# A 72-row window for each chunk of edges, and a ring of four groups of gathered rows, in a graph layer with a routed feed-forward

## The chip, the core and the metric

The kernel runs on one core of one Trainium2 chip. The metric is the device time of one execution in microseconds (us). Before the change three runs took 771.39, 772.2 and 776.62 us, median 772.2 us. The engines are called by the profile's names: PE is TensorE's matmul and PEld its weight load, DVE is VectorE, ACT is ScalarE, POOL is GpSimd, SP is SyncE.

## The reference

Everything is float32. There are 3125 nodes of 256 features and 50,000 edges, sorted by their destination.

```
h   = layernorm(x)                                  # no affine part
x   = x + segment_sum(edge_weight * (h @ w_nbr)[src], dst) + h @ w_own + bias
t   = layernorm(layernorm(x))                       # the block's own norm comes on top of the outer one
logits = layernorm(x) @ Wr + br;  p = softmax;  the two best of 8 experts, weights renormalised
e(t) = gelu((t * ln_g + ln_b) @ W1[e] + b1[e]) @ W2[e] + b2[e]      # 256 -> 1024 -> 256
x   = x + sum over the two experts of weight * e(t)
```

Since the destinations are sorted, 128 consecutive edges (a chunk) touch about 8 nodes, and 8 chunks (a group) about 64.

## The kernel before, in words

**Tiles, groups, chunks.** The nodes, with 32 empty rows ahead, make 25 tiles of 128 rows (NT). The edges make 392 chunks of 128, in 49 groups of CG = 8 (NG). Group g adds to the 128 node rows that begin at row 64 g, so that neighbouring groups overlap by half; a tile is complete when its two groups and the overlaps of its neighbours are in.

**The sum over edges.** For each chunk, POOL issues one indirect DMA (L315, `gather`) that fetches 128 source rows of 256 features from the normalised table `tab` into a slot of the ring `G`. The ring has RING = 3 groups, 24 slots. DVE makes a one-hot matrix `S` (L509): for each edge a row of 128 columns with the edge's weight in the column of its destination. PE multiplies: for each half of the features, G's 128 columns are the stationary operand and S's 128 columns move (L991). A float32 matmul is recorded as two MATMUL instructions, so a group makes 8 x 2 x 2 = 32. The result is the group's sum, features by 128 nodes, in one of two PSUM banks; `add_group` on DVE (L586, L589) adds its halves to the tiles' sums.

**The first three groups** are gathered from raw `x` before the table exists, and are normalised in place (L489 to L499 on DVE, L890 on ACT).

**A stage** is one tile i of the main loop on each engine. PE's order from i = 5 on (`SOON`): first half of group 2i; transposes of tile i-1 (L1015); second half of group 2i; router logits of tile i-1 (L1024); one row tile of the experts brought in and transposed (L1043); second expert layer of the tile before (L1072); ranks (L1033, L1034); first expert layer (L1056); group 2i+1; the second layer again; the products with `w_own` and `w_nbr` for tile i (L1003, L1007); the first layer of the stage's second expert tile. In stages 1 to 4 the logits stand ahead of the group's second half, and in stages 0 to 2 there are no expert tiles. After stage 23 come group 48, tile 24, and the expert tiles that are left, with no gather any more.

**POOL's order in an iteration i:** gathers of the first half of group 2i; two scatters of a routed tile's rows to the experts' buckets (L359, `to_buckets(i - 2)`, which waits for DVE's `place_i` and ACT's `zrow` of that tile); gathers of the second half of group 2i; an add of an expert tile's output into `out` (L371, `add_rows`); eight gathers of group 2i+1; another add. A gather of group g waits until PE has finished group g - RING (L347). The engines run their own queues in program order; nothing is reordered but by these waits.

**The one-hots** of groups 2i+2 and 2i+3 stand between the small dependent steps of the routing on DVE (`one_hot(hots, k)`); in stages 0 to 4 they stand in one block after `add_group(2 * i)` (L763). The first three groups' stand in the raw part (L519).

**SP** loads the expert weights of each tile (L225) and its rows from the buckets (L235); the rows of expert tile 0 wait for the scatters of tiles 0 and 1.

**The guard.** A count on DVE and PE at the start (L441 to L447, L947) finds whether each edge's row lies inside its window. If one does not, every engine takes a general path with loops over all edges (the `If(bad)` blocks). With these inputs and the window of before, the rows within a window lie between 29 and 107, of 0 to 127.

Of the kernel before, what the change touches and what calls it, by code (L numbers as in the profile page):

```python
# [5 lines left out]
P = 128  # L6
# [7 lines left out]

FRONT = 32
CG = 8
RING = 3
EPS = 1e-5
BUCKET = 4096
EDGES_A_ROW = 16  # L20
# [3 lines left out]
def gnn_moe(nc, x, src_t, dst_t, wgt_t, w_nbr, w_own, bias, Wr, br, W1x, W2, out):  # L24
# [26 lines left out]
    NTG = NT // TG  # L51
    BY_ACT = 4
    SLOTS = RING * CG
    Q = 4
    NQ = SLOTS // Q
    LEAD = 3
# [17 lines left out]
    with ctx:  # L74
# [14 lines left out]
        wx = sb("wx", NW * WX)  # L89
        xg_stage = [wx[:, k * TG * D:(k + 1) * TG * D] for k in range(NTG)]  # L90
        G = sb("G", SLOTS * D)
        S = sb("S", SLOTS * P)
        xs = sb("xs", NT * D)
        hid_t = sb("hid_t", 2 * KH * P)
        dst_row, inside = hid_t[:, 0:NCH], hid_t[:, NCH:2 * NCH]
# [18 lines left out]
        pad = sb("pad", ROW)  # L114

        stat, mv = sb("stat", 2 * TG * 6), sb("mv", NT * 2)
        stat_r, mv_r = sb("stat_r", CG * 6), sb("mv_r", SLOTS * 2)
        rstd_r, nmr_r = sb("rstd_r", SLOTS), sb("nmr_r", SLOTS)
        rstd, nmr_x = sb("rstd", NT), sb("nmr_x", NT)
        own_t, xn_t = sb("own_t", KD * P), sb("xn_t", 2 * D)  # L120
        agg = sb("agg", 3 * KD * P)
# [164 lines left out]
        def _(pool):  # L286
# [14 lines left out]
                          allow_small_or_imprecise_dtypes=True).then_inc(consts_ready, 1)  # L301

            iota(iota_f[:, :], [[1, P]], 0, 0)
            iota(rel_base[:, :], [[-(P // 2), NG], [0, CG]], FRONT, 0)
            iota(iota_e[:, :], [[0, 2], [1, E]], 0, 0)
            iota(bucket_at[:, :], [[BUCKET, E]], P, 0)
            iota(node_id[:, :], [[P, NT]], 0, 1)
# [8 lines left out]
                                        in_offset=bass.IndirectOffsetOnAxis(ap=at, axis=0)).then_inc(done, 16)  # L316

            pool.wait_ge(idx_ready, 1)
            for c in range(SLOTS):
                gather(G[:, c * D:(c + 1) * D], idx[:, c:c + 1], gathered[c // Q], x)  # L320
            pool.wait_ge(xn_out, 16 * NTG)
            pool.wait_ge(bad_ready, 1)
            bad = pool.value_load(bad_i[0:1, 0:1], min_val=0, max_val=1)
            with pool.If(bad):
                pool.wait_ge(raw_ready, RING)
                with pool.Fori(0, NT) as w:
                    with pool.Fori(0, NG) as g:
                        pool.wait_ge(r_done, w * NG + g + 1)
                        pool.tensor_copy(r_stage[:, :], idx[:, ds(g * CG, CG)]).then_inc(r_staged, 1)
                        pool.wait_ge(r_staged, w * NG + g + 1)  # L330
                        pool.sem_inc(carried, 1)
                        for k in range(CG):
                            gather(G[:, k * D:(k + 1) * D], r_stage[:, k:k + 1], r_gathered[k])
                    pool.wait_ge(r_added, w * NG + NG + 1)
                    pool.sem_inc(carried, 1)
                    pool.dma_start(sums[ds(w * P, P), :], y[:, 0:D]).then_inc(r_out, 16)
                pool.wait_ge(r_out, 16 * NT)
                pool.wait_ge(r_tab, 1)
                pool.dma_start(tab, sums).then_inc(r_out, 16)
                pool.wait_ge(r_out, 16 * NT + 16)  # L340
                for c in range(SLOTS):
                    gather(G[:, c * D:(c + 1) * D], idx[:, c:c + 1], r_again)
                pool.sem_inc(carried, 1)

# [70 lines left out]
        def _(dve):  # L415
# [25 lines left out]
            n = step(dve.tensor_tensor(rel[:, :], dst_sb[:, :], rel_base[:, :], ALU.add))  # L441
            after(n)
            step(dve.tensor_scalar(inside, rel[:, :], 0.0, None, ALU.is_ge))
            after(step(dve.tensor_scalar(dst_row, rel[:, :], float(P), None, ALU.is_lt)))
            after(step(dve.tensor_tensor(inside, inside, dst_row, ALU.mult)))
            after(step(dve.tensor_reduce(n_bad[:, 0:1], inside, AX.X, ALU.add)))
            dve.tensor_scalar(n_bad[:, 1:2], n_bad[:, 0:1], -1.0, float(NCH), ALU.mult, ALU.add).then_inc(edge_tables, 1)  # L447
# [54 lines left out]
            def one_hot(g, k):  # L502
                c = g * CG + k
                if g >= NG:
                    return
                s = c % SLOTS
                if k == 0 and g >= RING:
                    dve.wait_ge(group_done, g - RING + 1)
                last = dve.tensor_scalar(S[:, s * P:(s + 1) * P], iota_f[:, :], rel[:, c:c + 1], wgt_sb[:, c:c + 1],  # L509
                                         ALU.is_equal, ALU.mult)  # L510
                if k == CG - 1:
                    last.then_inc(s_ready, 1)

            dve.wait_ge(wgt_in, 16)
            for g in range(RING):
                if g:
                    dve.wait_ge(raw_stat, g)
                raw_stats(g)
                for k in range(CG):  # L519
                    if k == 2:  # L520
                        raw_scales(g)
                    one_hot(g, k)
# [2 lines left out]
            bad = dve.value_load(bad_i[0:1, 0:1], min_val=0, max_val=1)  # L525
            with dve.If(bad):
                acc = y[:, 0:D]
                dve.wait_ge(s_ready, RING)
                dve.memset(acc, 0.0).then_inc(r_clear, 1)
                dve.sem_inc(r_added, 1)  # L530
                with dve.Fori(0, NT) as w:
                    with dve.Fori(0, NG) as g:
                        dve.wait_ge(r_done, w * NG + g + 1)
                        dve.wait_ge(r_clear, w + 1)
                        for k in range(CG):
                            last = dve.tensor_scalar(S[:, k * P:(k + 1) * P], iota_f[:, :],
                                                     dst_row[:, ds(g * CG + k, 1)], wgt_sb[:, ds(g * CG + k, 1)],
                                                     ALU.is_equal, ALU.mult)
                        last.then_inc(r_s, 1)
                        dve.wait_ge(r_done, w * NG + g + 2)  # L540
                        dve.wait_ge(r_added, w * NG + g + 1)
                        dve.tensor_tensor(acc, acc, ps_x[:, 0, 0:D], ALU.add).then_inc(r_added, 1)
                    dve.wait_ge(r_out, 16 * w + 16)
                    dve.sem_inc(carried, 1)
                    dve.tensor_scalar(dst_row, dst_row, float(-P), None, ALU.add)
                    dve.memset(acc, 0.0).then_inc(r_clear, 1)

                dve.wait_ge(r_clear, NT + 1)
                dve.tensor_scalar(own_place_i[:, 0:1], own_place_i[:, 0:1], 4, None, ALU.arith_shift_right)
                dve.tensor_scalar(own_place_i[:, 1:2], own_place_i[:, 1:2], EDGES_A_ROW - 1, None, ALU.bitwise_and  # L550
                                  ).then_inc(r_clear, 1)
                dve.wait_ge(r_clear, NT + 2)
                dve.tensor_copy(own_place[:, :], own_place_i[:, :])
                dve.tensor_scalar(rel[:, :], rel_base[:, :], 0.0, None, ALU.mult)
                dve.tensor_scalar(wgt_sb[:, :], rel_base[:, :], 0.0, None, ALU.mult).then_inc(r_clear, 1)
                dve.wait_ge(r_clear, NT + 3)
                rel_k = rel[:, :].rearrange("p (g k) -> p g k", k=CG)
                for k in range(CG):
                    last = dve.tensor_scalar(rel_k[:, :, k], rel_k[:, :, k], own_place[:, 0:1],
                                             float(FRONT + k * (P // EDGES_A_ROW)), ALU.add, ALU.add)  # L560
                dve.tensor_scalar(wgt_sb[:, :], wgt_sb[:, :], own_place[:, 1:2], 0.0, ALU.add, ALU.is_equal
                                  ).then_inc(r_clear, 1)
                dve.wait_ge(r_clear, NT + 4)
                dve.tensor_tensor(inside, rel[:, :], rel_base[:, :], ALU.subtract).then_inc(r_clear, 1)
                dve.wait_ge(r_clear, NT + 5)
                dve.tensor_scalar(idx[:, :], inside, float(FRONT), None, ALU.add).then_inc(r_tab, 1)
                dve.wait_ge(r_tab, 1)
                for c in range(SLOTS):
                    last = dve.tensor_scalar(S[:, c * P:(c + 1) * P], iota_f[:, :], rel[:, c:c + 1], wgt_sb[:, c:c + 1],
                                             ALU.is_equal, ALU.mult)  # L570
                last.then_inc(r_s, 1)

            def add_group(g):
# [231 lines left out]
        def _(act):  # L805
# [73 lines left out]
                                   ps_h[:, j // 4, j % 4 * P:(j % 4 + 1) * P], ACT.Gelu,  # L879
                                   bias=wx[:, w * WX + AT_B1 + j:w * WX + AT_B1 + j + 1]).then_inc(m_g, 1)  # L880

            for g in range(RING):
                act.wait_ge(raw_stat, g + 1)
                act.activation(rstd_r[:, g * CG:(g + 1) * CG], mv_r[:, 2 * g * CG + 1:2 * (g + 1) * CG:2], ACT.Sqrt,
                               bias=eps_sb[:, :]).then_inc(raw_std, 1)
# [57 lines left out]
        def _(pe):  # L943
# [17 lines left out]
            with pe.If(bad):  # L961
# [9 lines left out]
                                             start=(k == 0), stop=(k == CG - 1))  # L971
                        last.then_inc(r_done, 1)
                pe.wait_ge(r_added, NT * NG + 1)
                pe.wait_ge(r_again, 16 * SLOTS)
                pe.wait_ge(r_s, NT * NG + 1)
                pe.sem_inc(carried, 1)

            def group(g, part=range(CG)):
                for k in part:
                    c = g * CG + k  # L980
                    s = c % SLOTS
                    if g < RING:
                        pe.wait_ge(raw_ready, g + 1)
                    elif c % Q == 0:
                        pe.wait_ge(gathered[c // Q % NQ], 16 * Q * (c // SLOTS + 1))
                    if k == 0:
                        pe.wait_ge(s_ready, g + 1)
                        if g >= 2:
                            pe.wait_ge(group_added, g - 1)
                    for d in range(KD):  # L990
                        last = pe.matmul(ps_agg[:, g % 2, d * P:(d + 1) * P], G[:, s * D + d * P:s * D + (d + 1) * P],  # L991
                                         S[:, s * P:(s + 1) * P], start=(k == 0 and d == 0),
                                         stop=(k == CG - 1), skip_group_check=True)
                if CG - 1 in part:
                    last.then_inc(group_done, 1)
# [189 lines left out]
```

## Time and profile before

| what | value |
|---|---|
| runs | 771.39, 772.2, 776.62 us; median 772.2 us |
| profiled execution | 770.88 us, of which the traced span is 769.0 us |
| PE busy | 677.7 us, 88% of the span; mean granted clock 0.966 of full speed |
| PEld busy | 639.8 us, 83% |
| POOL busy | 518.8 us, 67%; indirect gathers from `tab` 353.5 us in 368 |
| DVE busy | 468.7 us, 61%; one-hots 124.7 us in 392 |
| ACT busy | 249.8 us, 32% |
| group matmuls (L991) | 202.4 us in 1568 records |

The busy time of an engine is the sum over its recorded instructions. Matmuls overlap in the pipeline, so their durations are longer than the distance from one start to the next; the distance is what a stream of them takes. On POOL the about 0.30 us between two DMA issues are recorded as idle time that nothing released ("issue"). In the rows of the trace, the number in square brackets is the idle time of the engine just before the instruction, and what ended it.

### The profile page before, as it was taken

To read this page: it belongs to the slowest core of one execution; us is meant where nothing else is said; L and a number is where in the kernel's file an instruction comes from. 1 tells how busy PE (TensorE), PEld (TensorE's weight loads), DVE (VectorE), ACT (ScalarE), POOL (GpSimd) and SP (SyncE) were. 2 spreads that over 40 slices of the span, in tenths; PEclk is the share of its full clock that TensorE was granted. 3 is DMA by queue.
4 is the path that set the end of the run, shared out by engine and by line. 5 is a ranking of instruction groups with operands and counts; after the bars stand their busy time and mean duration, and the time that the engine had idled before them with its cause. 6 is when DMAs were issued, how large, how long until landed. Compare 5 with 4: busy or idle time off the path is not lost. (4 is left out here: it accounts for less than half of the span.)

```text
span 769.0 us, 15899 instructions
## 1 busy us (share of the span) xinstructions
PE 677.7 (88%) x4820; PEld 639.8 (83%) x4820; DVE 468.7 (61%) x2552; ACT 249.8 (32%) x756; POOL 518.8 (67%) x524
## 2 busy tenths in 40 slices
PE   0475789999999999998998999999899999999993
PEld 0364679899999989998898998989888898899993
DVE  7977657756766576557556655855666475776110
ACT  3841023223423233332224232223323223344341
POOL 7767756777777777777777777777777775322211
PEclk9997679999999999999999999999999999999997
DMA  9869955776677557666756675576667566576641
GB/s 289 289 238 276 401 182 173 240 210 198 202 224 240 167 179 245 222 180 186 241 175 181 232 233 171 180 246 189 173 225 238 168 179 220 141 212 211 182 139 17
DMA packets 59080, 159.47 MB, mean 207 GB/s; under 512 B 10928, under 2 KB 36784, under 8 KB 50928
## 3 DMA queue, kind: packets, MB, share of 16 engines
q1 hardware_dynamic: 29856, 93.17, 35.3%
q0 software_dynamic: 29136, 65.23, 30.9%
q8 instruction: 43, 0.70, 0.4%
q14 instruction: 45, 0.37, 0.1%
HBM read 136.80 MB, written 21.56 MB: 206 GB/s over the span
## 5 line engine op out<-in xcount | busy, mean ns | idle before, releaser
L315 POOL DMA_INDIRECT G<-tab,idx x368 | 353.5, 961 | 113.2 <-issue 110.3
L878 ACT ACTIVATE hid_t<-ps_h,wx 128x128 f32<-128x128 f32 x440 | 125.4, 368 | 340.1 <-PE ps_h L1056 340.1
L991 PE MATMUL ps_agg<-S,G 128*128 128x128 f32 x1568 | 202.4, 288 | 33.3 <-DMA G<-tab,idx 29.2
L991 PEld LDWEIGHTS ps_agg<-S,G 128*128 128x128 f32 x1568 | 193.7, 203 | 38.5 <-DMA G<-tab,idx 33.5
L1056 PE MATMUL ps_h<-xe_t,wx 128*128 128x128 f32 x1760 | 208.9, 277 | 0.3 <-ACT xe_t L866 0.3
L1056 PEld LDWEIGHTS ps_h<-xe_t,wx 128*128 128x128 f32 x1760 | 205.2, 193 | 2.1 <-issue 0.4
L1072 PE MATMUL ps_o<-w_sb,hid_t 128*128 x880 | 199.2, 379 | 0.6 <-issue 0.4
L1072 PEld LDWEIGHTS ps_o<-w_sb,hid_t 128*128 128x128 f32 x880 | 163.0, 190 | 20.9 <-issue 1.0
L371 POOL DMA_INDIRECT out<-y,y_idx x55 | 88.7, 1612 | 82.7 <-DVE y L744 59.3
L509 DVE TENSOR_SCALAR S<-iota_f,rel,wgt_sb 128x128 f32<-128x128 f32 x392 | 124.7, 361 | 0.0
L741 DVE TENSOR_TENSOR y<-ps_o,wx 128x256 f32<-128x256 f32 x55 | 23.3, 424 | 132.3 <-PE ps_o L1072 125.9
L359 POOL DMA_INDIRECT buckets<-zrow,place_i x50 | 49.7, 994 | 36.7 <-issue 18.3
L866 ACT ACTIVATE xe_t<-ps_t,wx 128x128 f32<-128x128 f32 x110 | 45.0, 470 | 86.3 <-PE ps_t L1043 86.3
L586 DVE TENSOR_TENSOR agg<-agg,ps_agg 128x128 f32<-128x128 f32 x48 | 13.7, 286 | 93.9 <-PE ps_agg L991 93.9
L609 DVE TENSOR_SCALAR root<-root,vs 128x1 f32<-128x1 f32 x150 | 40.7, 271 | 3.4
L1007 PE MATMUL ps_x<-wnbr_sb,agg 128*128 128x256 f32 x100 | 27.8, 403 | 6.1 <-DVE agg L589 6.1
L849 ACT ACTIVATE zrow<-z,nmr,root 128x256 f32<-128x256 f32 x50 | 27.2, 594 | 9.7 <-DVE nmr L646 9.7
L315 POOL DMA_INDIRECT G<-x,idx x24 | 23.4, 973 | 7.2 <-issue 7.2
L1007 PEld LDWEIGHTS ps_x<-wnbr_sb,agg 128*128 128x128 f32 x100 | 19.7, 201 | 9.8 <-DVE agg L589 7.1
L613 DVE SCALAR_TENSOR_TENSOR root<-root 128x1 f32<-128x1 f32 x150 | 24.2, 161 | 5.1
L953 PE MATMUL ps_z<-ident,xn_t 128*128 128x128 f32 x50 | 10.0, 282 | 19.1 <-ACT xn_t L829 19.1
L1003 PE MATMUL ps_x<-wown_sb,own_t 128*128 128x256 f32 x100 | 25.8, 381 | 0.0
(118 smaller groups left out, 574.3 us busy)
## 6 DMA issues: line engine op xcount, KB each, us to landing
wx<-W1x SPq DMA_DIRECT2D x55, 1158.0 KB, 6.0
w_sb<-W SPq DMA_DIRECT2D x8, 1024.0 KB, 14.2
xe<-buckets SPq DMA_DIRECT2D x55, 129.0 KB, 5.4
G<-tab,idx POOLq DMA_INDIRECT x368
xs<-x SPq DMA_DIRECT2D x5, 640.0 KB, 10.6
tab<-wx SPq DMA_DIRECT2D x5, 640.0 KB, 7.6
out<-xs SPq DMA_DIRECT2D x25, 128.0 KB
buckets<-pad SPq DMA_DIRECT2D x8, 129.0 KB, 17.1
```

Source lines behind the costliest of these rows:

```text
L315: pool.indirect_dma_start(out=to, out_offset=None, in_=rows, in_offset=bass.IndirectOffsetOnAxis(ap=at, axis=0)).then_inc(done, 16)
L359: pool.indirect_dma_start(out=buckets, out_offset=bass.IndirectOffsetOnAxis(ap=place_i[:, 2 * b + k:2 * b + k + 1], axis=0), in_=zrow[:, ( ...
L371: pool.indirect_dma_start(out=out, out_offset=bass.IndirectOffsetOnAxis(ap=y_idx[:, k:k + 1], axis=0), in_=y[:, k * D:(k + 1) * D], in_off ...
L509: last = dve.tensor_scalar(S[:, s * P:(s + 1) * P], iota_f[:, :], rel[:, c:c + 1], wgt_sb[:, c:c + 1], ALU.is_equal, ALU.mult)
L609: n = step(dve.tensor_scalar(r[:, 4:5], r[:, j + 1:j + 2], r[:, j + 1:j + 2], v[:, j + 1:j + 2], ALU.mult, ALU.mult))
L849: last = act.activation(zrow_v[:, t % 2, k, 0:D], z[:, :], ACT.Identity, bias=nmr[:, :], scale=root[:, 8 + 5:8 + 6])
L866: last = act.activation(xe_t[:, (k * KD + d) * P:(k * KD + d + 1) * P], ps_t[:, 0, d * P:(d + 1) * P], ACT.Identity, bias=wx[:, w * WX + A ...
L878: act.activation(hid_t[:, (k * KH + j) * P:(k * KH + j + 1) * P], ps_h[:, j // 4, j % 4 * P:(j % 4 + 1) * P], ACT.Gelu, bias=wx[:, w * WX ...
L991: last = pe.matmul(ps_agg[:, g % 2, d * P:(d + 1) * P], G[:, s * D + d * P:s * D + (d + 1) * P], S[:, s * P:(s + 1) * P], start=(k == 0 an ...
L1007: last = pe.matmul(ps_x[:, 0, 0:D], agg_v[:, t % 3, d, :], wnbr_sb[:, d * D:(d + 1) * D], start=False, stop=(d == KD - 1))
L1056: last = pe.matmul(ps_h[:, j // 4, j % 4 * P:(j % 4 + 1) * P], wx[:, at:at + P], xe_t[:, (k * KD + d) * P:(k * KD + d + 1) * P], start=(d ...
L1072: last = pe.matmul(ps_o[:, 0, 0:D], hid_t[:, (k * KH + j) * P:(k * KH + j + 1) * P], w2_sb[:, ds(e * (KH * D) + j * D, D)], start=(j == 0) ...
```

## The change

Chunk k of a group (k = 0 to 7) gets its own window of 72 of the group's 128 rows, beginning at row 8 k: AHEAD = 128 / 2 / 8 = 8 and SPAN = 128 - 7 x 8 = 72. The rows of an edge are counted from the chunk's window (`rel_base` falls by 8 more for each chunk), the guard tests against 72, the one-hots are 72 columns wide, and the matmul writes 72 columns of PSUM at the chunk's offset. With these inputs the rows within a window lie between 28 and 52, of 0 to 71. The stationary operand, the number of matmuls and their order stay. The ring holds four groups instead of three (32 slots of `G`, 32 of the narrower `S`); the raw part at the start keeps three (RAW). No instruction is added, taken out or moved on any engine in the normal path; waits that are counted by RING are for one group earlier. In particular the gathers of group 3 wait for no group at all, and those of group g for group g - 4.

```diff
-RING = 3
+RING = 4
+RAW = 3
...
     SLOTS = RING * CG
+    AHEAD = P // 2 // CG
+    SPAN = P - (CG - 1) * AHEAD
...
-        S = sb("S", SLOTS * P)
+        S = sb("S", SLOTS * SPAN)
...
-            iota(rel_base[:, :], [[-(P // 2), NG], [0, CG]], FRONT, 0)
+            iota(rel_base[:, :], [[-(P // 2), NG], [-AHEAD, CG]], FRONT, 0)
...
             pool.wait_ge(idx_ready, 1)
-            for c in range(SLOTS):
+            for c in range(RAW * CG):
                 gather(G[:, c * D:(c + 1) * D], idx[:, c:c + 1], gathered[c // Q], x)
...
-            after(step(dve.tensor_scalar(dst_row, rel[:, :], float(P), None, ALU.is_lt)))
+            after(step(dve.tensor_scalar(dst_row, rel[:, :], float(SPAN), None, ALU.is_lt)))
...
                 if k == 0 and g >= RING:
                     dve.wait_ge(group_done, g - RING + 1)
-                last = dve.tensor_scalar(S[:, s * P:(s + 1) * P], iota_f[:, :], rel[:, c:c + 1], wgt_sb[:, c:c + 1],
-                                         ALU.is_equal, ALU.mult)
+                last = dve.tensor_scalar(S[:, s * SPAN:(s + 1) * SPAN], iota_f[:, 0:SPAN], rel[:, c:c + 1],
+                                         wgt_sb[:, c:c + 1], ALU.is_equal, ALU.mult)
...
-            for g in range(RING):
+            for g in range(RAW):
...
-                    if g < RING:
+                    if g < RAW:
                         pe.wait_ge(raw_ready, g + 1)
                     elif c % Q == 0:
                         pe.wait_ge(gathered[c // Q % NQ], 16 * Q * (c // SLOTS + 1))
...
                     for d in range(KD):
-                        last = pe.matmul(ps_agg[:, g % 2, d * P:(d + 1) * P], G[:, s * D + d * P:s * D + (d + 1) * P],
-                                         S[:, s * P:(s + 1) * P], start=(k == 0 and d == 0),
+                        at = d * P + k * AHEAD
+                        last = pe.matmul(ps_agg[:, g % 2, at:at + SPAN], G[:, s * D + d * P:s * D + (d + 1) * P],
+                                         S[:, s * SPAN:(s + 1) * SPAN], start=(k == 0 and d == 0),
                                          stop=(k == CG - 1), skip_group_check=True)
```

The rest of the diff is in the general path: it takes RAW where it took RING, and spreads its one-hots by the new windows.

## Rows read from the trace of the kernel before

**Rows 1.** POOL by line, 140 to 640 us: busy, mean ns | idle before

```profile
L315 POOL DMA_INDIRECT G<-tab,idx x300 | 288.0, 960 | 91.4 <-issue 90.2 <-ACT zrow L849 1.2
L371 POOL DMA_INDIRECT out<-y,y_idx x37 | 60.2, 1628 | 11.3 <-issue 10.7 <-DVE y L744 0.6
L359 POOL DMA_INDIRECT buckets<-zrow,place_i x38 | 37.8, 994 | 11.7 <-issue 11.3 <-DVE place_i L705 0.5
```

**Rows 2.** The tile G's instructions: duration ns min/median/max, first and last start

```profile
L315 POOL DMA_INDIRECT G<-tab,idx x368: 942/949/1119, 36.2 to 644.6; - x184
```

**Rows 3.** PE's waits, 140 to 640 us: total, times, longest

```profile
PE ps_agg L991 <- DMA G<-tab,idx: 22.6, 14, 3.0
```

**Rows 4.** PE's timeline in one stage: start, length, what, [idle before]

```profile
410.39 2.05 PE L991 MATMUL ps_agg<-S,G 128*128 128x128 f32 x16 [3.00 <-DMA G<-tab,idx]
412.28 0.51 PE L1024 MATMUL ps_x<-wr_sb,z_t 128*128 128x8 f32 x4
412.64 0.42 PE L1043 MATMUL ps_t<-ident,xe 128*128 128x128 f32 x2
...
420.81 3.74 PE L991 MATMUL ps_agg<-S,G 128*128 128x128 f32 x32
424.38 3.62 PE L1072 MATMUL ps_o<-w_sb,hid_t 128*128 x16
```

**Rows 5.** The page's costliest groups: two DVE lines with two scalar pointers

```profile
L509 DVE TENSOR_SCALAR S<-iota_f,rel,wgt_sb 128x128 f32<-128x128 f32 x392 | 124.7, 361 | 0.0
...
L609 DVE TENSOR_SCALAR root<-root,vs 128x1 f32<-128x1 f32 x150 | 40.7, 271 | 3.4
```

**Rows 6.** POOL's timeline, 36 to 131 us: the four rows with long idle time

```profile
36.23 0.95 POOL L315 DMA_INDIRECT G<-tab,idx  x1 [1.34 <-PE ps_agg L991]
...
58.14 1.03 POOL L359 DMA_INDIRECT buckets<-zrow,place_i  x1 [2.03 <-ACT zrow L849]
...
103.45 1.00 POOL L359 DMA_INDIRECT buckets<-zrow,place_i  x1 [4.88 <-issue]
...
130.62 0.99 POOL L359 DMA_INDIRECT buckets<-zrow,place_i  x1 [2.60 <-DVE place_i L705]
```

**Rows 7.** DVE's timeline, 39 to 44 us: one-hots ahead of tile 0's sums

```profile
39.56 1.62 DVE L509 TENSOR_SCALAR S<-iota_f,rel,wgt_sb 128x128 f32<-128x128 f32 x6
...
41.50 2.14 DVE L509 TENSOR_SCALAR S<-iota_f,rel,wgt_sb 128x128 f32<-128x128 f32 x8
```

**Rows 8.** PE's timeline, 44 to 108 us

```profile
44.08 2.07 PE L1007 MATMUL ps_x<-wnbr_sb,agg 128*128 128x256 f32 x4 [2.80 <-DVE agg L589]
...
100.04 0.69 PE L1043 MATMUL ps_t<-ident,xe 128*128 128x128 f32 x2 [2.81 <-DMA xe<-buckets]
...
107.53 3.74 PE L991 MATMUL ps_agg<-S,G 128*128 128x128 f32 x32
```

**Rows 9.** DVE's timeline: expert tile 1, ahead of tile 3's places

```profile
128.71 0.43 DVE L741 TENSOR_TENSOR y<-ps_o,wx 128x256 f32<-128x256 f32 x1 [1.04 <-PE ps_o L1072]
```

**Rows 10.** POOL's timeline: last gathers of groups 46 and 47

```profile
617.95 0.95 POOL L315 DMA_INDIRECT G<-tab,idx  x1 [0.30 <-issue]
...
629.94 0.95 POOL L315 DMA_INDIRECT G<-tab,idx  x1 [0.30 <-issue]
```

**Rows 11.** PE's timeline from group 46 to the last matmuls

```profile
624.25 2.05 PE L991 MATMUL ps_agg<-S,G 128*128 128x128 f32 x16 [0.64 <-DMA G<-tab,idx]
...
634.67 3.74 PE L991 MATMUL ps_agg<-S,G 128*128 128x128 f32 x32
...
651.71 0.39 PE L1033 MATMUL ps_x<-so_far,ones 128*128 128x16 f32 x2 [0.38 <-DVE so_far L678]
...
652.17 2.03 PE L991 MATMUL ps_agg<-S,G 128*128 128x128 f32 x16
...
752.98 3.62 PE L1072 MATMUL ps_o<-w_sb,hid_t 128*128 x16
```

**Rows 12.** PE's timeline: a group half after another wait for gathers

```profile
463.12 3.24 PE L991 MATMUL ps_agg<-S,G 128*128 128x128 f32 x16 [2.33 <-DMA G<-tab,idx]
```

More of the change, by code:

```diff
@@ L116, in gnn_moe @@
         stat, mv = sb("stat", 2 * TG * 6), sb("mv", NT * 2)
-        stat_r, mv_r = sb("stat_r", CG * 6), sb("mv_r", SLOTS * 2)
-        rstd_r, nmr_r = sb("rstd_r", SLOTS), sb("nmr_r", SLOTS)
+        stat_r, mv_r = sb("stat_r", CG * 6), sb("mv_r", RAW * CG * 2)
+        rstd_r, nmr_r = sb("rstd_r", RAW * CG), sb("nmr_r", RAW * CG)
         rstd, nmr_x = sb("rstd", NT), sb("nmr_x", NT)
@@ L324, in _ @@
             with pool.If(bad):
-                pool.wait_ge(raw_ready, RING)
+                pool.wait_ge(raw_ready, RAW)
                 with pool.Fori(0, NT) as w:
@@ L340, in _ @@
                 pool.wait_ge(r_out, 16 * NT + 16)
-                for c in range(SLOTS):
+                for c in range(RAW * CG):
                     gather(G[:, c * D:(c + 1) * D], idx[:, c:c + 1], r_again)
@@ L527, in _ @@
                 acc = y[:, 0:D]
-                dve.wait_ge(s_ready, RING)
+                dve.wait_ge(s_ready, RAW)
                 dve.memset(acc, 0.0).then_inc(r_clear, 1)
@@ L556, in _ @@
                 dve.wait_ge(r_clear, NT + 3)
[L557 to L560, printed above, removed]
+                dve.tensor_scalar(rel[:, :], rel[:, :], own_place[:, 0:1], float(FRONT), ALU.add, ALU.add)
                 dve.tensor_scalar(wgt_sb[:, :], wgt_sb[:, :], own_place[:, 1:2], 0.0, ALU.add, ALU.is_equal
@@ L567, in _ @@
                 dve.wait_ge(r_tab, 1)
-                for c in range(SLOTS):
-                    last = dve.tensor_scalar(S[:, c * P:(c + 1) * P], iota_f[:, :], rel[:, c:c + 1], wgt_sb[:, c:c + 1],
-                                             ALU.is_equal, ALU.mult)
+                for c in range(RAW * CG):
+                    last = dve.tensor_scalar(S[:, c * SPAN:(c + 1) * SPAN], iota_f[:, 0:SPAN], rel[:, c:c + 1],
+                                             wgt_sb[:, c:c + 1], ALU.is_equal, ALU.mult)
                 last.then_inc(r_s, 1)
@@ L880, in gelu @@
                                    bias=wx[:, w * WX + AT_B1 + j:w * WX + AT_B1 + j + 1]).then_inc(m_g, 1)
-            for g in range(RING):
+            for g in range(RAW):
                 act.wait_ge(raw_stat, g + 1)
@@ L973, in _ @@
                 pe.wait_ge(r_added, NT * NG + 1)
-                pe.wait_ge(r_again, 16 * SLOTS)
+                pe.wait_ge(r_again, 16 * RAW * CG)
                 pe.wait_ge(r_s, NT * NG + 1)
```

## The prediction, written before the changed kernel ran

> **What bounds the kernel now.** By share of the span TensorE looks like the bound, and the change makes its group matmuls narrower. I read the stages first. GpSimd by line, from 140 to 640 us [rows 1]: 288.0 + 60.2 + 37.8 = 386.0 us busy and 91.4 + 11.3 + 11.7 = 114.4 us idle, together the whole window. The reader is to see what the idle time is: 112.2 of the 114.4 us are released by nothing, which is the 0.30 us between any two issues; only some 2 us wait for another engine. So GpSimd issues without a pause for 500 us, and a gather costs it 960 ns + 0.30 us = 1.26 us. An iteration (16 gathers, 2 scatters, 2 adds) is 16 x 1.26 + 2 x 1.3 + 2 x 1.93 = 26.6 us. Next, TensorE's waits in the same window: 14 waits for gathers, 22.6 us [rows 3]. The engine with the larger busy share is the one that waits. Between 140 and 640 us the kernel is bound by GpSimd's issues, and TensorE has about 1.2 us of slack in each of the window's 19 stages. Last, TensorE's timeline after group 48 [rows 11]: from there to the end, 100 us, there is no gather, and the time is TensorE's own and untouched by the change. So the question is by how much the last gathers, and TensorE behind them, come earlier.
>
> **Narrower matmuls.** 32 instructions take from 420.81 to 424.38 us, 112 ns each [rows 4]. None of the trace moves 72 columns. From below: 72/128 of it, 63 ns, if only the moving columns count. From above: 112 ns, if they do not count. Between: four instructions of 8 columns take from 412.28 to 412.64 us, 90 ns each [rows 4], so something that does not shrink with the columns takes 90 ns, and the stationary side, still 128 x 128, is what those share. 72 columns stand nearer to the 8-column row, because their own share (63) is below its 90; I take 90, a saving of 22 ns, 1.4 us in a stage of 64. The Trainium skill (TensorE: Matmul & The Clock Gate, LDWEIGHTS) has a rule against the change: a weight load costs its columns over 1.2 GHz, whatever moves, which for 128 columns is 107 ns as an estimate; by it the saving is 5 ns, in place of 22. The 90 ns row is below that rule.
>
> In all 1568 x 22 ns = 34 us leave TensorE. In the GpSimd-bound stages they buy nothing: they turn into waits for gathers, which in the window should grow from 22.6 to 22.6 + 19 x 1.4 = 49 us.
>
> **Ring of four.** It lets a gather be issued a group earlier. Of GpSimd's idle time from 140 us on, none is put down to TensorE [rows 1], so there it buys nothing. Earlier there is one such wait: the first gather from the table, 1.34 us, 1.04 beyond the usual 0.30 [rows 6]. It goes, but GpSimd then arrives 1.0 us earlier at the scatter of tile 0, which already waits for ScalarE's rows. That gain is lost there: zero.
>
> **Narrower one-hots.** 361 ns at 128 columns, 271 ns at one column with the same two scalar pointers [rows 5]: 0.71 ns a column, 40 ns for 56 columns, from below nothing. 392 of them save 16 us of VectorE, beside other work in the long middle. On the path are the 6 + 8 ahead of tile 0's sums [rows 7]: TensorE's product waits for VectorE there [rows 8], and tile 0's rows and the scatter at 58.14 us [rows 6] hang on that. 14 x 40 ns = 0.56 us; I take 0.5. The one-hots of stages 1 and 2 come before scatters for which GpSimd is the later side.
>
> **What of GpSimd's early waits goes.** Beyond 0.30 us each they are 1.04, 1.73, 4.58 and 2.30 us [rows 6], 9.65 together; each microsecond that the fourth scatter comes earlier moves every gather after it. The first two are dealt with: 0.5. The third, at 103.45 us, hangs on TensorE's rows of expert tile 0, which came late from memory [rows 8], after the scatter of tile 1; I let it move with GpSimd by the same 0.5 (from both sides: 0, if memory is the limit, and 5.1, if the wait vanishes). The fourth, at 130.62 us, waits for tile 3's places, which VectorE makes after expert tile 1, for which it waits on TensorE [rows 9]. TensorE is without a gap from 100.04 us to there, with groups 7 (32 matmuls [rows 8]) and 8 (32): 64 x 22 ns = 1.4 us. By 63 ns it would be 3.1, but no more than the 2.30 us of the wait can go. Sum: 0.5 + 1.4 = **1.9 us** (0 to 2.8).
>
> **The end.** A gather lands some time after its issue: the last of group 46's is issued by 618.90 us and TensorE is released at 624.25: 5.35 us [rows 10, 11]. Group 47's last, issued by 630.89, is then there at 636.24. TensorE reached that half at 634.67 + 16 x 0.112 = 636.46, 0.2 us later; now it is early and starts when they land. That gives 0.2 us, the half's 16 matmuls 0.35. From there the order is rigid (second layer, products, first layer, then tile 23's small steps) and VectorE's masks release the ranks at 651.71, just ahead of group 48's last half [rows 11]. That half gives another 0.35; its last gather, begun at 644.6 [rows 2], lands by 644.6 + 0.95 + 5.35 = 650.9, early enough. Sum **0.9 us** (0.2 at 112 ns, 1.8 at 63).
>
> Together 2.8 us. Against the profiled execution, 770.9: 768.1. That execution lies 1.3 us below the median of the runs, which gives 769.4. I put **768.5 us**. Costed at nothing: everything from 131 to 624 us, covered by GpSimd. If that cover were gone (gathers cheaper), TensorE's slack would be what counts. What is late next in every stage is the second half of group 2i, as now.
>
> **Rivals.**
>
> *The matmuls stay near 110 ns* (the stationary load covers the columns). For it: PEld and PE take turns on every matmul. Against it: the 90 ns row. Then 0.5 + 0.3 + 0.3 remain: 770. This is also the case in which the change does not do what it says. 0.14.
>
> *The early waits vanish entirely*, because the earlier gathers ease the traffic before 100 us and expert tile 0's rows land 4.6 us sooner. For it: the largest wait is there, and memory, not an engine, ends it. Against it: the order of issue is the same and its bytes too. 9.65 + 0.9 + about 1 of cadence: 760. 0.10.
>
> *A cheaper gather.* If something on VectorE holds GpSimd up while it writes a gather's descriptors, shorter one-hots free it. The row [rows 2]: minimum 942, median 949, mean 960 ns [rows 1]. Half the gathers are within 7 ns of the fastest although VectorE is busy beside them; all the time above the minimum is 368 x 18 ns = 6.6 us. At most 768.5 - 6.6 = 762. 0.04. The Trainium skill (SBUF — State Buffer, Who interferes with whom) has a rule behind it: a VectorE tensor-scalar operation in a two-port mode keeps GpSimd out of the port pair that it writes descriptors through, for its whole length; the trace shows little of that.
>
> *TensorE bound after all*, the 34 us carried to the end: 737. For it: TensorE's share of busy time. Against it: GpSimd's issues without a gap [rows 1]. 0.05.
>
> *Slower: the clock.* After a wait of 2.33 us, a half group took 3.24 us instead of 2.05 [rows 12, 4]: a stretch at the lower level of 1.2 GHz in place of 2.4. After 3.00 us it did not [rows 4]. The waits grow to about 1.2 + 1.4 = 2.6 us a stage, so such stretches come more often. One costs at least 1.2 us, less than the wait, so it is paid out of TensorE's slack. It decides only if the clock stays low for more than 2.6 us of full-speed work in each stage: with two such stretches of 2 us each, 4 - 2.6 = 1.4 us in 19 stages, 27 us: 795. Against it: a slow stretch eats the wait that causes the next one. 0.05.
>
> **Numbers.** My forecast, 0.62, has 766 to 770.5 as its own range. The range 761 to 772.5 holds it, the first rival and the third, and no gain at all with the spread of the runs; outside lie the vanished waits, the 737 and the 795 (0.20). A change of 1% is 7.7 us, about what a measurement of this kernel tells from none. Faster: 0.10 + 0.04 + 0.05, less a little for their milder forms: 0.17. Slower: 0.05. Within 1%: 0.78.
>
> **What would show it.** Group matmuls at a distance of 90 ns (63: my upper gains; 107 and more: the first rival). GpSimd without waits after about 128.5 us, its scatters at about 57.6, 103 and 128.7, its last gather at about 642.7. TensorE's waits for gathers near 49 us in the window, mostly before the second halves. I am wrong if gathers take another time than 0.95 us, if GpSimd waits for anything after 130 us, or if the granted clock falls below 1 for most of a stage.

## The result, and the profile after

The changed kernel took 777.56 us (median of 20 runs, 771.23 to 782.63), the kernel before 772.87 beside it (769.32 to 776.62): a ratio of 1.0061, interval [1.0045, 1.0076]. The forecast was 768.5 and the range 761 to 772.5: the sign is wrong, and the time lies outside. The profiled execution took 778.79 us, its span 776.9; its mean granted clock is 0.937, where it was 0.966. The two profiled executions lie 7.9 us apart, the medians 4.7 us: what is read below from the two traces explains that pair, and the prices of the parts come from the timed runs.

**The matmuls.** PE's timeline, a whole group in the long middle: start, length, what. It answers to the group of 32 in [rows 4].

```profile
423.03 3.69 PE L992 MATMUL ps_agg<-S,G 128*128 128x72 f32 x32
426.56 0.64 PE L1073 MATMUL ps_o<-w_sb,hid_t 128*128 x2
```

From 423.03 to 426.56 us, 3.53 us for 32: 110.3 ns each, where 128 columns took 111.6 [rows 4]. 56 columns fewer save 1.3 ns, not 22.

**The clock.** The page's second part, the granted clock in 40 slices of about 19 us, in tenths; first the changed kernel, then the kernel before.

```profile
PEclk9985579999999989998999998999799998899997
```

```profile
PEclk9997679999999999999999999999999999999997
```

The reader is to see three places: the slices from 39 to 97 us are lower than before, the middle has four slices below 9, and the two slices after 641 us are at 8; the kernel before has neither of the last two. The same by stretches, again after and then before (of PEclk's column, the third from the end, the rest is busy time by engine):

```profile
30.00:130.00 100.00, 87.42 (x460) 82.53 (x461) 63.92 (x329) 26.09 (x67) 69.09 (x71) 0.76 0.78 253
140.00:640.00 500.00, 485.45 (x3494) 459.56 (x3493) 304.27 (x1703) 157.61 (x494) 385.88 (x375) 0.97 0.68 206
640.00:685.00 45.00, 41.56 (x246) 37.40 (x245) 29.05 (x170) 12.47 (x39) 16.21 (x14) 0.89 0.53 158
```

```profile
30.00:130.00 100.00, 77.05 (x478) 71.12 (x479) 67.24 (x338) 27.12 (x68) 69.17 (x71) 0.83 0.77 255
140.00:640.00 500.00, 475.68 (x3490) 452.37 (x3489) 312.98 (x1702) 157.27 (x494) 385.59 (x375) 0.99 0.67 206
640.00:685.00 45.00, 42.12 (x287) 38.76 (x286) 32.97 (x206) 15.31 (x49) 16.21 (x14) 1.00 0.60 175
```

The clock has two levels, 1.2 and 2.4 GHz, so 0.76 is a mixture of both. It is too high, for no trace has a low reading ahead of the first fall of the clock, which comes here behind 50 us: from 20 to 40 us the changed kernel's reads 1.00 (the number behind the brackets, in a view of PE alone), while its matmuls stand twice as far apart as later on.

```profile
20.00:40.00 20.00, 10.02 (x46) 1.00 0.78 273
```

So the level at the start is read from distances below, and clocks are compared from 60 us on. In the middle the same matmuls keep PE busy for 485.5 us where it was 475.7: time was added to TensorE, not taken from it.

**The start.** PE's timeline, the matmuls of groups 0, 1 and 3:

```profile
30.67 13.93 PE L992 MATMUL ps_agg<-S,G 128*128 128x72 f32 x64 [3.33 <-ACT G L890]
44.40 2.01 PE L1004 MATMUL ps_x<-wown_sb,own_t 128*128 128x256 f32 x4
...
56.77 6.94 PE L992 MATMUL ps_agg<-S,G 128*128 128x72 f32 x32
```

64 matmuls from 30.67 to 44.40 us are 215 ns each, about twice 110. Group 3's are at 211 ns from 56.77 us on, where the clock is recorded, at 0.50 (56 to 60 us). So TensorE works without a gap for 13.9 us and is at the lower level to the end of it. Groups 0 and 1 in the kernel before, behind the same wait:

```profile
30.73 5.22 PE L991 MATMUL ps_agg<-S,G 128*128 128x128 f32 x32 [3.36 <-ACT G L890]
36.58 3.84 PE L991 MATMUL ps_agg<-S,G 128*128 128x128 f32 x32 [0.62 <-ACT G L890]
```

There the second half of group 0 and all of group 1 are at the higher level, and both are done at 40.4 us instead of 44.6. POOL's timeline: the first gather from the table, then the first scatter (tile 0) and the fourth (tile 3), as in [rows 6]:

```profile
35.26 0.95 POOL L318 DMA_INDIRECT G<-tab,idx  x1 [0.31 <-issue]
...
59.57 0.99 POOL L362 DMA_INDIRECT buckets<-zrow,place_i  x1 [4.48 <-ACT zrow L849]
...
133.01 0.99 POOL L362 DMA_INDIRECT buckets<-zrow,place_i  x1 [2.94 <-DVE place_i L705]
```

The first gather is 1.0 us earlier than in [rows 6] and its wait for PE is gone, as foretold; the first scatter waits longer for it and is 1.4 us later, because tile 0's sums leave TensorE later. The fourth is at 133.01 instead of 130.62; not every execution with a narrow start shows such a delay there (the table below).

**The middle.** POOL by line and PE's wait for gathers, 140 to 640 us, to be held against [rows 1] and [rows 3]:

```profile
L318 POOL DMA_INDIRECT G<-tab,idx x301 | 288.8, 959 | 91.7 <-issue 91.4 <-DMA out<-y,y_idx 0.3
L374 POOL DMA_INDIRECT out<-y,y_idx x38 | 61.9, 1629 | 11.6 <-issue 11.6
L362 POOL DMA_INDIRECT buckets<-zrow,place_i x36 | 35.8, 994 | 11.0 <-issue 11.0
```

```profile
PE ps_agg L992 <- DMA G<-tab,idx: 12.5, 10, 2.6
```

GpSimd still issues without a pause, and a gather still takes 959 ns. TensorE's waits fell from 22.6 to 12.5 us, where the prediction had 49. The last gather starts at 646.61 us (before 644.6 [rows 2]): the 2 us of the start, passed on.

**The end.** PE's timeline from group 48's second half on; it answers to [rows 11].

```profile
653.91 3.14 PE L992 MATMUL ps_agg<-S,G 128*128 128x72 f32 x16
...
657.27 1.91 PE L1004 MATMUL ps_x<-wown_sb,own_t 128*128 128x256 f32 x4
658.97 1.91 PE L1008 MATMUL ps_x<-wnbr_sb,agg 128*128 128x256 f32 x4
660.68 3.94 PE L1073 MATMUL ps_o<-w_sb,hid_t 128*128 x16
...
670.97 5.40 PE L1073 MATMUL ps_o<-w_sb,hid_t 128*128 x16 [0.38 <-issue]
...
759.92 3.62 PE L1073 MATMUL ps_o<-w_sb,hid_t 128*128 x16
```

In the kernel before, the row that answers to L1004:

```profile
654.26 1.03 PE L1003 MATMUL ps_x<-wown_sb,own_t 128*128 128x256 f32 x4
```

The half group takes 3.14 us instead of 2.03, and wide matmuls behind it, which the change does not touch, are at the lower level too (granted clock 0.50 from 655 to 660 us): 1.91 us for four that take 1.03 at 2.4 GHz, and 5.40 for sixteen that take 3.62. From the half group to the last block of 16 it is 106.0 us, before 100.8 [rows 11]. Between these two executions the 7.9 us of the spans are then 1.7 (the half group starts later), 5.2 (this stretch) and 1.0 behind the last block.

### The profile page after: what moved, and what is told of

Read it like the earlier page. It is cut to its first block and busy times, and to the rows that moved or that the text cites. A ratio compares the mean times of both kernels' runs of the same rounds, so it can differ in the third digit from the quotient of the medians.

```text
span 776.9 us, 15899 instructions
## 1 busy us (share of the span) xinstructions
PE 704.2 (91%) x4820; PEld 663.7 (85%) x4820; DVE 458.1 (59%) x2552; ACT 250.6 (32%) x756; POOL 518.6 (67%) x524
## 5 line engine op out<-in xcount | busy, mean ns | idle before, releaser
L992 PE MATMUL ps_agg<-S,G 128*128 128x72 f32 x1568 | 207.7, 294 | 17.3 <-DMA G<-tab,idx 13.9
L992 PEld LDWEIGHTS ps_agg<-S,G 128*128 128x128 f32 x1568 | 203.2, 211 | 21.2 <-DMA G<-tab,idx 17.0
L1073 PE MATMUL ps_o<-w_sb,hid_t 128*128 x880 | 212.1, 397 | 1.2 <-issue 1.2
L1073 PEld LDWEIGHTS ps_o<-w_sb,hid_t 128*128 128x128 f32 x880 | 171.9, 200 | 25.4 <-issue 1.9
L512 DVE TENSOR_SCALAR S<-iota_f,rel,wgt_sb 128x72 f32<-128x72 f32 x392 | 113.3, 337 | 0.0
L1004 PE MATMUL ps_x<-wown_sb,own_t 128*128 128x256 f32 x100 | 29.5, 423 | 0.0
L1044 PE MATMUL ps_t<-ident,xe 128*128 128x128 f32 x110 | 23.3, 296 | 4.0 <-DMA xe<-buckets 4.0
## 6 DMA issues: line engine op xcount, KB each, us to landing
out<-xs SPq DMA_DIRECT2D x25, 128.0 KB
```

Of the source, the lines that this page charges most:

```text
L512: last = dve.tensor_scalar(S[:, s * SPAN:(s + 1) * SPAN], iota_f[:, 0:SPAN], rel[:, c:c + 1], wgt_sb[:, c:c + 1], ALU.is_equal, ALU.mult)
L992: last = pe.matmul(ps_agg[:, g % 2, at:at + SPAN], G[:, s * D + d * P:s * D + (d + 1) * P], S[:, s * SPAN:(s + 1) * SPAN], start=(k == 0 a ...
L1004: pe.matmul(ps_x[:, 0, 0:D], own_t[:, d * P:(d + 1) * P], wown_sb[:, d * D:(d + 1) * D], start=(d == 0), stop=False)
L1073: last = pe.matmul(ps_o[:, 0, 0:D], hid_t[:, (k * KH + j) * P:(k * KH + j + 1) * P], w2_sb[:, ds(e * (KH * D) + j * D, D)], start=(j == 0) ...
```

## The experiments

All ten were timed against the kernel before, in three batches in which its own median was 770.4 (A to D), 769.9 (E, F, I, J) and 772.1 us (G, H); so the ratios are compared, not the medians. The last three columns are of the one profiled execution: the granted clock from 60 to 100, 140 to 640 and 640 to 685 us; the start of the fourth scatter; and the time from group 48's second half to the last block of 16.

| kernel | one-hots | groups that move 72 columns | ring | median us | ratio, interval | clock | fourth scatter, us | end, us |
|---|---|---|---|---|---|---|---|---|
| before | 128 | none | 3 | | 1 | .68 .99 1.00 | 130.6 | 100.8 |
| the change | 72 | all | 4 | 777.6 | 1.0061 [1.0045, 1.0076] | .59 .97 .89 | 133.0 | 106.0 |
| A ring of three | 72 | all | 3 | 776.3 | 1.0080 [1.0050, 1.0109] | .59 .96 .92 | 129.2 | 103.3 |
| B narrow one-hots only | 72 | none | 3 | 769.2 | 0.9976 [0.9962, 0.9990] | .78 .99 1.00 | 128.2 | 100.8 |
| C narrow matmuls only | 128 | all | 3 | 775.7 | 1.0074 [1.0048, 1.0101] | .63 .97 .96 | 130.7 | 102.4 |
| D 32 columns | 72 | all, six of eight chunks 32 | 3 | 783.6 | 1.0154 [1.0130, 1.0179] | .59 .93 .89 | 134.6 | 105.9 |
| E wide at the start | 72 | 10 to 48 | 3 | 773.2 | 1.0044 [1.0023, 1.0065] | .79 .96 .89 | 129.6 | 105.8 |
| F wide at the end | 72 | 0 to 43 | 3 | 771.6 | 1.0023 [1.0005, 1.0041] | .63 .97 1.00 | 130.3 | 100.9 |
| G wide at both ends | 72 | 10 to 43 | 3 | 769.9 | 0.9977 [0.9961, 0.9992] | .86 .97 .96 | 128.0 | 102.5 |
| H wide in the middle | 72 | 0 to 9, 44 to 48 | 3 | 775.6 | 1.0057 [1.0032, 1.0082] | .63 .99 .92 | 130.6 | 103.5 |
| I fillers, narrow | 72 | all | 3 | 774.2 | 1.0056 [1.0033, 1.0078] | .59 .95 .96 | 127.9 | 102.4 |
| J fillers, wide | 72 | none | 3 | 770.2 | 0.9996 [0.9977, 1.0014] | .68 .99 1.00 | 129.8 | 100.8 |

The theory after the result: a matmul's distance is set by the load of its 128 stationary columns (the same in every run here, so this is argued), and fewer moving columns save nothing (this the runs show); TensorE is also granted its higher level less, and that costs where its own time is on the path. The rivals are the ring of four, the one-hots, and a loss spread over the middle. A ring of four beside 128-wide matmuls was not run; the ring is tested by taking it away.

### A to D: which part, and how much of it

**A.** `RING = 3` in the changed kernel, all else as it is.

> Ring of three, 72 columns in the one-hots and in the matmuls. Theory (the narrow matmuls keep TensorE's granted clock at the lower level, at the start and at the last group): like the changed kernel, 1.004 to 1.008 of the time before; group matmuls at 217 ns in the first two groups, and at the lower level in stages 1 and 2. Rival (the ring of four, by gathers that come earlier, costs the time): 0.995 to 1.001.

The loss stays: 1.0080. The two intervals overlap, so the ring of four is worth nothing that these runs can tell. POOL's fourth scatter in A:

```profile
129.19 0.99 POOL L362 DMA_INDIRECT buckets<-zrow,place_i  x1 [0.78 <-DVE place_i L705]
```

That is 3.8 us ahead of the changed kernel's, with the first two groups as slow. The profiled execution of A took 772.46 us, near the low end of its 771.68 to 780.86; whether the ring or the spread of executions makes the 3.8 us stays open.

**B.** One-hots of 72 columns in slots of 128 that ScalarE sets to zero once; the matmuls move 128.

```diff
-    S[:, s * SPAN:(s + 1) * SPAN], iota_f[:, 0:SPAN], ...
+    S[:, s * P + k * AHEAD:s * P + k * AHEAD + SPAN], iota_f[:, 0:SPAN], ...
...
-    ps_agg[..., at:at + SPAN], G[...], S[:, s * SPAN:(s + 1) * SPAN]
+    ps_agg[..., d * P:(d + 1) * P], G[...], S[:, s * P:(s + 1) * P]
```

> Ring of three; one-hots write 72 columns into slots of 128 that ScalarE zeroes once at the start, and the matmuls move 128 columns as before. Theory: the clock is that of before, 0.996 to 1.002 of its time, first two groups done by about 40.3 us. Rival (shorter one-hots move VectorE's steps so that TensorE idles at worse places): 1.004 to 1.008.

0.9976: the part of the change that helps. PE's first two groups and POOL's fourth scatter in B:

```profile
30.67 9.54 PE L995 MATMUL ps_agg<-S,G 128*128 128x128 f32 x64 [3.33 <-ACT G L892]
```

```profile
128.20 0.99 POOL L362 DMA_INDIRECT buckets<-zrow,place_i  x1 [2.60 <-DVE place_i L706]
```

Behind the same 3.33 us wait the wide stream goes up to the higher level on its way: 9.5 us for what takes 13.9 with 72 columns. Without fillers, group 1 ends at 40.2 to 40.8 us where these matmuls are wide (before, B, E, G) and at 44.6 to 44.7 where they are narrow (the change, A, C, D, F, H).

**C.** The reverse: one-hots of 128, of which the matmul moves the chunk's 72.

```diff
-    S[:, s * SPAN:(s + 1) * SPAN]
+    S[:, s * P + k * AHEAD:s * P + k * AHEAD + SPAN]
```

> Ring of three, one-hots of 128 columns, matmuls that move the 72 columns of the chunk's window out of them. Theory: all of the loss is here, 1.004 to 1.008, with group matmuls at 110 ns in the fast stretches and about 217 ns in the slow ones, the first two groups done at about 44.4 us. Rivals (the ring, the one-hots): 0.998 to 1.002.

1.0074, and the first two groups again in one piece at the lower level:

```profile
30.77 13.93 PE L992 MATMUL ps_agg<-S,G 128*128 128x72 f32 x64 [3.43 <-ACT G L890]
```

So the matmuls carry the loss by themselves, with one-hots as they were.

**D.** Chunks 1 to 6 of each group move only their middle 32 columns; with these inputs all their edges lie there.

```diff
-    at = d * P + k * AHEAD;  ... at:at + SPAN
+    o, w = (0, SPAN) if k in (0, CG - 1) else (24, 32)
+    at = d * P + k * AHEAD + o;  ... at:at + w
```

> As the 72-column kernel with a ring of three, but six of each group's eight chunks move only 32 columns (those that the edges use). If the distance of 110 ns is set by the stationary side, it stays at 110 ns; if columns count at all, it falls towards 90. Theory on the clock: still fewer columns in the same time, so the granted clock is lower in more stretches, and the time 1.006 to 1.03. Rival (the clock falls only by idle time): as the 72-column kernel with a ring of three, within 0.2%.

PE's timeline of a group, then the stretch from 140 to 640 us, then POOL's fourth scatter:

```profile
433.28 3.69 PE L993 MATMUL ps_agg<-S,G 128*128 128x72 f32 x32
436.80 1.51 PE L1074 MATMUL ps_o<-w_sb,hid_t 128*128 x6
```

```profile
140.00:640.00 500.00, 494.50 (x3428) 464.88 (x3428) 300.76 (x1680) 153.86 (x482) 383.53 (x373) 0.93 0.67 204
```

```profile
134.59 0.99 POOL L362 DMA_INDIRECT buckets<-zrow,place_i  x1 [5.77 <-DVE place_i L705]
```

32 still take 3.52 us, 110 ns each (the row names the form of its first). The clock in the middle is 0.99, 0.96 and 0.93 for 128, 72 and 32 columns (B, A, D), and the ratios go 0.9976, 1.0080, 1.0154. With 32 columns TensorE is busy for 494.5 of 500 us: the slack of the middle is nearly used up. Whether its end moves as well is not shown: the last gather is at 651.3 us, 516.7 behind the fourth scatter, and in the other kernels this is 512.9 to 515.7.

### E to H: where it costs

The same kernel as B, but only some groups move 128 columns: `o, w = (0, P) if wide(g) else (k * AHEAD, SPAN)`.

**E**, groups 0 to 9 wide:

> One-hots of 72 columns in zeroed 128-wide slots, ring of three; the matmuls of groups 0 to 9 move 128 columns, those of groups 10 to 48 move 72. Theory (narrow moving sides keep TensorE at 1.2 GHz in places where its own time is on the path: the first five stages and the end): the first two groups take about 9.5 us again and not 13.9, the four early scatters stand near 57, 75, 101 and 128 us, the last gather near 644, and only the loss behind group 48 stays, 2 to 5 us: 1.002 to 1.005 of the kernel before. Rival (the loss is spread over the long middle, where narrow matmuls make TensorE late for the ring): early scatters as told, but the last gather at 646 or later and 1.007 as with all groups narrow.

1.0044, clock 0.79 from 60 to 100 us as in B (0.78), 0.89 behind group 48 as in the changed kernel.

**F**, groups 44 to 48 wide:

> The same, but groups 44 to 48 move 128 columns and groups 0 to 43 move 72. Theory: the first two groups take 13.9 us, the last gather stands at 645 to 647 us, and behind group 48 the clock is back at 2.4 GHz: from group 48's last half to the last matmul group 101 us as in the kernel before, where the changed kernel had 106. 1.002 to 1.004. Rival (the slow stretches at the end come from what the long middle left behind, not from the narrow matmuls beside them): 106 us there and 1.007.

1.0023. From group 48's second half to the last block it is 100.85 us again, at a clock of 1.00:

```profile
652.92 2.03 PE L995 MATMUL ps_agg<-S,G 128*128 128x128 f32 x16
...
753.77 3.62 PE L1076 MATMUL ps_o<-w_sb,hid_t 128*128 x16
```

**G**, both ends wide:

> One-hots of 72 columns in 128-wide slots, ring of three; groups 0 to 9 and 44 to 48 move 128 columns, groups 10 to 43 move 72. Theory (narrow matmuls cost where TensorE's own time is on the path, and the long middle, bound by GpSimd's issues, covers them): the two gains of the one-sided kernels add up, 1.0080 - 0.0036 - 0.0057 = 0.9987, within 0.002 of the kernel whose matmuls are all 128 wide (0.9976), although the granted clock between 140 and 640 us is 0.96 to 0.97 and not 0.99. Rival (the lower clock takes TensorE's slack in the middle, and a slow stretch near stage 23 is carried to the end): 1.002 to 1.005.

**H**, the middle wide:

> The reverse: groups 10 to 43 move 128 columns, groups 0 to 9 and 44 to 48 move 72. Theory: the loss is all in the ends, so 1.006 to 1.009, as with all groups narrow, the first two groups take 13.9 us, the fourth scatter stands at 130 to 133 us, and the middle's clock is back at 0.99 without any gain from it. Rival (the middle counts): 1.003 or less.

The middle in B, G and H:

```profile
140.00:640.00 500.00, 477.33 (x3486) 453.32 (x3485) 303.14 (x1698) 157.29 (x494) 383.65 (x374) 0.99 0.66 205
140.00:640.00 500.00, 483.81 (x3493) 458.48 (x3493) 304.86 (x1702) 157.61 (x494) 385.57 (x376) 0.97 0.67 205
140.00:640.00 500.00, 476.06 (x3490) 451.97 (x3489) 306.33 (x1702) 157.29 (x494) 385.47 (x376) 0.99 0.67 206
```

G leaves 34 of 49 groups narrow and has the middle's lower clock, 0.97 with 483.8 us busy, and is as fast as B: 0.9977 against 0.9976. H has the middle's high clock, 476.1 us busy, and gains little from it: 1.0057, a shade below the expected 1.006 to 1.009, whose lower bound lies in its interval. From G, a narrow start costs 1.0023 - 0.9977 = 0.46% (3.5 us) and a narrow end 1.0044 - 0.9977 = 0.67% (5.2 us); by the intervals each is uncertain by about 2 us either way. Together they are 1.1%; A, with both and the middle, is 1.0% above G, and H, with both, 0.8%. So the loss lies at the two ends, and the middle covers its own.

The single traces are less even than these sums. The 4 us that a narrow start loses in groups 0 and 1 are 1 to 3 us at the fourth scatter (A, C, F and H against B and G), and E, wide there, has 129.6. The end is 100.8 to 100.9 us in four kernels with wide ends, but 102.5 in G, whose end is wide as well; with narrow ends it is anything from 102.4 to 106.0. Each is one execution; how the slow stretches differ from one execution to the next was not looked at, so these prices are those of the timed runs.

### I and J: does work ahead of the stream lift the clock?

**I** puts four matmuls of 256 columns, read by nobody, into TensorE's wait ahead of group 0 of A. **J** does so in B, with four more ahead of the neighbour products of tiles 0 and 1, and three ahead of the transposes of tiles 1 and 2.

```diff
+    def fill(n):
+        for _ in range(n):
+            pe.matmul(ps_t[:, 0, D:2 * D], ones[:, :], wnbr_sb[:, 0:D], start=True, stop=True)
+    fill(4)
```

> All matmuls 72 columns, ring of three, and four matmuls of 256 columns into an unused part of a PSUM bank (their result is read by nobody) in TensorE's 3.3 us wait ahead of the first group. Theory (the clock follows what TensorE did just before, and the narrow stream only fails to raise it): the first two groups start at 2.4 GHz and take 7 to 10 us in place of 13.9; the early scatters come 3 to 4 us earlier; 1.002 to 1.005. Rival (the narrow stream itself holds the lower level, whatever ran ahead of it): most of the 13.9 us stays, and 1.008 as without the fillers.

PE's timeline in I, first the start, then the stage of tile 23:

```profile
27.14 3.62 PE L962 MATMUL ps_t<-wnbr_sb,ones 128*128 128x256 f32 x8
30.68 3.91 PE L997 MATMUL ps_agg<-S,G 128*128 128x72 f32 x32
36.64 6.09 PE L997 MATMUL ps_agg<-S,G 128*128 128x72 f32 x32 [2.05 <-ACT G L890]
...
620.11 2.48 PE L997 MATMUL ps_agg<-S,G 128*128 128x72 f32 x16 [1.15 <-DMA G<-tab,idx]
...
623.65 5.91 PE L1078 MATMUL ps_o<-w_sb,hid_t 128*128 x16
...
633.86 3.69 PE L997 MATMUL ps_agg<-S,G 128*128 128x72 f32 x32
```

The fillers run at the lower level, and group 0 behind them, with its 72 columns, at the higher one: 3.91 us. Narrow matmuls are not slow by themselves. But behind a wait of 2.05 us group 1 is mostly at the lower level again. The fourth scatter is at 127.9, the last gather at 641.2, 5.4 us earlier than in the changed kernel and 2.2 earlier than in A (643.3), and the gain does not arrive (the spans of I and A are both 770.6 us): a stretch at the lower level in the last stage (5.91 us for sixteen that take 3.62) lets TensorE reach group 47 at 633.86, 13.75 us behind group 46's half, where the kernel before needed 10.42 [rows 11]. The ratio, 1.0056 against A's 1.0080, is just above the expected 1.002 to 1.005, and the intervals of I and A overlap.

> One-hots of 72 columns, matmuls of 128, ring of three, and fillers of 256 columns in TensorE's waits: four ahead of group 0, four ahead of the neighbour products of tiles 0 and 1, three ahead of the transposes of tiles 1 and 2. Theory: the granted clock between 30 and 100 us goes from about 0.8 to over 0.9, the first two groups take 7.2 to 8 us in place of 9.5, the fourth scatter stands at 124 to 126 us in place of 128.2, and the run is 0.991 to 0.996 of the kernel before. Rival (a wait elsewhere, the rows of expert tile 0 from memory, holds the third scatter at 101 us): the fourth scatter not before 127.5 and 0.997 as without the fillers.

The start of J:

```profile
27.14 3.48 PE L964 MATMUL ps_t<-wnbr_sb,ones 128*128 128x256 f32 x8
30.68 3.84 PE L1000 MATMUL ps_agg<-S,G 128*128 128x128 f32 x32
36.38 5.47 PE L1000 MATMUL ps_agg<-S,G 128*128 128x128 f32 x32 [1.86 <-ACT G L892]
```

The expectation fell: 0.9996, not below 0.996. Group 0 is at the higher level, but groups 0 and 1 end at 41.7 us and not at the expected 38 to 39, the clock from 60 to 100 us is 0.68 where B has 0.78, and the fourth scatter is at 129.8, later than B's 128.2. The fillers moved the lower level and did not remove it; by what rule it comes back between 60 and 100 us stays open.

B and G are the versions that beat both kernels, each by about 0.24% against the kernel before; they keep the narrow one-hots and give up narrow matmuls where TensorE's time is on the path.

## Why the prediction was wrong

**The bound was read rightly.** GpSimd waits for other engines for less than 5 of the 500 us from 140 to 640 in every kernel here, and G shows what that is worth: 6.5 us more of TensorE time in the middle than in B (483.8 for 477.3) cost nothing that the runs can tell.

**The first step that failed is the 90 ns for a narrow matmul.** It measured 110.3 ns. It was chosen between 63 and 112 by the row of four 8-column instructions, from 412.28 to 412.64 us [rows 4]. They follow a stream of 128-column matmuls, and the distance was taken over the whole short group, from its first start to the next line's. The same four behind a wait take 0.47 us in the kernel before, 117 ns each:

```profile
122.50 0.61 PE L1024 MATMUL ps_x<-wr_sb,z_t 128*128 128x8 f32 x4 [0.47 <-ACT z_t L842]
122.97 2.03 PE L991 MATMUL ps_agg<-S,G 128*128 128x128 f32 x16
```

The place of [rows 4] on PEld in the kernel before, a view that was not read (start, length; one weight load of the four is 0.19 us long):

```profile
412.17 0.53 PEld L1024 LDWEIGHTS ps_x<-wr_sb,z_t 128*128 128x128 f32 x4
...
420.70 3.65 PEld L991 LDWEIGHTS ps_agg<-S,G 128*128 128x128 f32 x32
```

(0.53 - 0.19) / 3 = 113 ns for 8 columns, (3.65 - 0.19) / 31 = 112 ns for 128: within a group the weight loads follow each other at one pace, with 8 or with 128 columns moving. The Trainium skill (TensorE: Matmul & The Clock Gate, LDWEIGHTS) was weighed and put aside: its columns over 1.2 GHz, an estimate of 107 ns for 128 columns, is within 4 ns of the 110 ns measured at 72 and at 32 columns while the clock is at its higher level; at the lower level the distance was 215 ns. The rival "the matmuls stay near 110 ns" (0.14) was right about them; its 770 took the clock as given, and that failed too. With 110 ns alone the sum gives that 770, inside the range; what put the time outside it is the clock.

**The second step that failed is the clock at both ends, put at nothing.** The clock stood at 0.05, as stretches in the middle's 19 stages that must exceed the slack. There the slowing came and was covered: TensorE's waits fell to 12.5 us instead of growing to 49. It was not looked for at the start and behind group 48, where the prediction's own sum has TensorE's time on the path ([rows 8], [rows 11]). There the change does nothing for the matmuls and leaves TensorE at 1.2 GHz for 13.9 us and for most of 653 to 661 us. E to G price these at 3.5 and 5.2 us; the prediction had 1.9 and 0.9 of gain.

**The early waits** were to shrink by 1.9 us, and the fourth scatter came 2.4 us later in the changed kernel's trace: the chain from tile 0's sums was right, the sign of the matmuls' term in it was not. With a ring of three the fourth scatter is between 1.4 us earlier and 0.1 later than before (A, C, F, H), so the 2.4 is one execution's and not the price of the start.

**One-hots.** The page's group after, against [rows 5]:

```profile
L512 DVE TENSOR_SCALAR S<-iota_f,rel,wgt_sb 128x72 f32<-128x72 f32 x392 | 113.3, 337 | 0.0
```

24 ns less each, not 40; 11.4 us in all, not 16. Their worth was put at 0.5 us on the path; B gains 0.24% of 770 us, 1.8 us (0.8 to 2.9 by its interval), with the clock from 60 to 100 us at 0.78 for 0.68. How much of B's gain is the shorter one-hots and how much the clock behind them was not separated.

**Right:** the ring of four buys nothing, its first wait goes and is lost at the first scatter; gathers keep their 949 ns; GpSimd waits for nothing from 134 to 640 us.

## What to carry to other kernels

Before narrowing a matmul's moving side, look at the weight loads' own pace: where they follow each other at the same distance for 8 and for 128 columns, fewer columns are no saving. Then ask what the narrower stream does to the granted clock, and price that where the engine has no slack (the start and the tail), not where it has; a part of the program that another engine bounds hides a slower TensorE for as long as its slack lasts (in D it was down to 5.5 of 500 us). A distance is read between starts within a long group of like instructions; over a short one, what runs ahead of it and behind it weighs as much.

## What the runs showed of the hardware

A float32 stream with 128 stationary columns runs at 110 to 112 ns for 32, 72 and 128 moving columns while it is at 2.4 GHz, but the granted clock from 140 to 640 us is 0.93, 0.95 to 0.97 and 0.99. A stream of 72 columns, busy without a gap for 13.9 us, was by its distances not raised from 1.2 to 2.4 GHz at all in any of the five kernels that begin with it (the changed one, A, C, F, H), and with 32 columns in most chunks (D) it was the same; with 128 columns (B) it was raised within 9.5 us; behind fillers of 256 columns the same stream ran at 2.4 GHz. The Trainium skill (TensorE: Matmul & The Clock Gate, What's actually happening) ties the level to how busy the engine has been of late; by PE's busy rows the narrow stream and B's wide one were both busy all the time, and only the wide one was raised, so the traces do not agree that busy time alone decides. And in I a stretch at the lower level in the last bound stage was carried into the tail: 3.3 us between groups 46 and 47.
